# Entering and leaving the last stage row by row: between the last row's feed-forward steps, and inside its recurrence and expert loop

## The chip, the cores and the metric

One core of a Trainium2 chip runs the whole program in one launch. The metric is device time in microseconds, the median of a few runs; lower is better. Five engines work beside each other, each in the order of its own queue: TensorE (PE, its weight loads shown as PEld), VectorE (DVE), ScalarE (ACT), GpSimd (POOL) and SyncE (SP), which here only issues DMAs. They meet at semaphores alone.

## The reference

The input is 4 rows of 512 tokens with 128 channels. A first block (layer norm, an RWKV time mix and channel mix) and six layers of windowed attention with gated feed-forward come first; then a last stage, on the normed sum of both:

```python
xn = _layernorm(x, axis=-1)
x = x + _L1_attn_ref(xn, ...) + _L1_ffn_ref(xn, ...)

# _L1_attn_ref: gated linear attention, 4 heads, dk = 16, dv = 32
gk = log_sigmoid(x @ Wgk1 @ Wgk2 + bgk2) / 16
S = exp(gk_t)[..., None] * S + k_t[..., None] * v_t[..., None, :]      # over the tokens
o_t = einsum('bhk,bhkv->bhv', q_t, S) * dk ** -0.5
o = o * rsqrt(mean(o * o) + EPS) * gw * silu(x @ Wg);  return o @ Wo

# _L1_ffn_ref: 8 experts, the two best of each token, softmax over their two logits
for e in range(8):
    out = out + gate[:, e:e + 1] * (gelu(tokens @ w1[e].T) @ w2[e].T)
```

## The kernel before

Everything is kept with channels on the 128 partitions and tokens along the free axis; a row is a tile of 128x512. The six layers are one long loop over units (`un`), a unit being half of a group of four heads of one row; 24 rows (6 layers by 4) pass through it, and each engine has its own copy of that loop with its own order. A row's output projection, norm and feed-forward (`project_out`, `mean`, `spread`, `gate`, `up`, `down` on TensorE; `centred`, `normed_row`, `gated`, `result` on VectorE; `gelu` on ScalarE) run as `row_work` in the units of the next row. The last row (number 23) has no next row, so the loop goes on for 13 units (`LAST`) that hold only its steps.

Then comes the last stage, for all four rows at a time. VectorE adds the residual (`fin_sum`), all engines make the layer norm (`layer_norm(3 * B, 4 * B)`), TensorE makes the gate, low-rank decay, k, q, v and router logits of every row (L657 to L676), ScalarE the sigmoid, the softplus (L976 to L980) and the decay, VectorE the low halves of k, q and the decay (k, q and the decay are each held as a high and a low half, so that a fast matmul can repeat them), the routing (`max`, `max_index`) and the gates of the experts. Eight groups of four 128x128 transposes turn the expert weights (L689). The weights are loaded once the last row is done (SP, L382).

The loop of recurrence and experts has B x DK = 64 steps t, 16 for each row, one for each index of dk. At step t TensorE repeats one k, one decay and one q over the 128 partitions (`repeat_k(t)` L699 into bank 0, `repeat_decay(t-1)` L706 into bank 1, `repeat_q(t-2)` L713 into bank 2); VectorE makes `kv(t)` (L1366), the scan over the tokens `scan(t-1)` (L1373) and `qs(t-2)` (L1381); POOL adds the result to `go` (L1560). Beside that, 32 pairs of row and expert m run: on even t TensorE does `expert_in(t/2)` (L720), two halves into banks 3 and 4 or, for odd m, 5 and 6; on odd t `expert_out(t//2 - 1)` (L730) into bank 7. ScalarE's queue is, for m = 0 to 31: `expert_gated(m-1)` (L1016, four copies out of bank 7 scaled by the gates), then the two gelus of m (L1028). POOL sums (`expert_sum`). What sets the order around the change are these queues and two waits in `expert_in` and `expert_out`:

```python
def expert_in(m):
    for h in range(2):
        if m >= 2:
            pe.wait_ge(z["eh_act"], 2 * (m - 2) + h + 1)
        pe.matmul(bank[3 + 2 * (m % 2) + h][:, :], ...)
def expert_out(m):
    pe.wait_ge(z["eh_act"], 2 * m + 2)
    if m: pe.wait_ge(z["ey_act"], m)
```

After the loop the four rows leave together: mean square of `go` (`mean_square`, L755), its reciprocal root on ScalarE, `gated_norm` on VectorE, `gla_out` (L761), `add_gla` (L1397), transposes to tokens (L776), the sum with the experts (L1407) and four output DMAs.

Of the kernel before, what the change touches and what calls it, by code (L numbers as in the profile page):

```python
# [14 lines left out]
NTOK = B * T  # L15
# [11 lines left out]
FIRST, LAST = -4, NU + 2 * UNITS - 3  # L27
# [22 lines left out]
PRE = 3  # L50

NORMED = [(0, 0), (0, 1), (0, 2), (1, 0), (0, 3), (1, 1), (1, 2), (1, 3)] + [(i, c) for i in (2, PRE) for c in range(B)]

# [20 lines left out]
def place_of(i, c):  # L74

    return NORMED.index((i, c)) + 1

# [18 lines left out]
def program(nc, x, params, lparams, w_tk, w_tv, w_tr, w_ck, w_cv, w_cr, wqkv, wo, w1, w2,  # L96
# [3 lines left out]
    with ctx:  # L100
# [42 lines left out]

        wraw = take(3 * INNER)
# [4 lines left out]
        rot_s = take(4 * T).rearrange("p (k t) -> p k t", k=4)  # L149
# [6 lines left out]
        qbd = take(2 * 2 * 2 * T).rearrange("p (s p2 h t) -> p s p2 h t", s=2, p2=2, h=2)  # L156
        kb = take(2 * 2 * (WIN + T)).rearrange("p (s p2 t) -> p s p2 t", s=2, p2=2)
# [3 lines left out]
        qst = take(2 * T).rearrange("p (a t) -> p a t", a=2)  # L161
        kst = take(2 * T).rearrange("p (a t) -> p a t", a=2)
        sqb = take(4 * T).rearrange("p (x a t) -> p x a t", x=2, a=2)


        pts = take(4 * 2 * 128).rearrange("p (j k c) -> p j k c", j=4, k=2)
# [11 lines left out]
        hh = take(3 * T).rearrange("p (j t) -> p j t", j=3)  # L178

# [26 lines left out]
        at[0] = phase_at  # L206
        xn2 = take(NTOK).rearrange("p (b t) -> p b t", b=B)

        gwk_s, gwq_s, gwv_s, gwg2_s, gwg_s, gwo_s = (take(128) for _ in range(6))
        gwg1_s = take(LR)  # L210
        vt = take(NTOK).rearrange("p (b t) -> p b t", b=B)
        egk = take(NTOK).rearrange("p (b t) -> p b t", b=B)
        gs = take(NTOK).rearrange("p (b t) -> p b t", b=B)
        go = take(NTOK).rearrange("p (b t) -> p b t", b=B)
        kvb = take(2 * T).rearrange("p (x t) -> p x t", x=2)
        sst = take(2 * T).rearrange("p (x t) -> p x t", x=2)
        tmp = take(2 * T).rearrange("p (x t) -> p x t", x=2)
        zb = take(T)
        g1s = take(T)
        az = take(2 * T).rearrange("p (x t) -> p x t", x=2)  # L220
        rt_s = take(E)
        top8 = take(TILES * 8).rearrange("p (m e) -> p m e", m=TILES)
        lg = take(TILES * 8).rearrange("p (m e) -> p m e", m=TILES)
        topi = ctx.enter_context(nc.sbuf_tensor("topi", [128, TILES * 8], mybir.dt.uint32))
        topf = take(TILES * 8).rearrange("p (m e) -> p m e", m=TILES)
        gate = take(TILES * 8).rearrange("p (m e) -> p m e", m=TILES)
        gpart = take(TILES * 8).rearrange("p (m e) -> p m e", m=TILES)
        gw12 = take(3 * TILES).rearrange("p (x m) -> p x m", x=3)
        iot = take(E)

        end_at = at[0]
        at[0] = 5 * 1024
        ew1_s = take(E * 2 * C).rearrange("p (e h c) -> p e h c", e=E, h=2)
        ew2_s = take(E * H2).rearrange("p (e f) -> p e f", e=E)
        assert at[0] <= phase_at
        at[0] = end_at
        w1t = take(E * H2).rearrange("p (e f) -> p e f", e=E)
        w2t = take(E * 2 * C).rearrange("p (e h c) -> p e h c", e=E, h=2)
        otok = take(NTOK).rearrange("p (m c) -> p m c", c=C)
        ht = take(2 * 2 * T).rearrange("p (s h t) -> p s h t", s=2, h=2)  # L240
# [7 lines left out]
        def group(names):  # L248
# [21 lines left out]
                  "gv_mm gv_copy gg_mm gg_dve gg_act "  # L270
                  "rk_mm rg_mm rq_mm kv_dve scan_dve qs_dve oadd gsq_act gms_mm gl_act gr_act gn_dve go_mm x1_dve "
# [5 lines left out]
        def _(sp):  # L277
# [61 lines left out]

            def load_weights(n, u):  # L340
                layer, b = n // B, n % B
                if b == 1 and u == 0 and layer + 1 < DEPTH:
                    need(sp, p["split"], piece(layer, 3, V))
                    load_qkv(layer + 1)
                if b == 0 and u == 2 and 0 < layer < DEPTH:
# [30 lines left out]
            need(sp, p["fres_dve"], ROWS)  # L376
            for dst, src in ((gwk_s[:, 0:64], gwk), (gwk_s[:, 64:128], gwk), (gwq_s[:, 0:64], gwq), (gwq_s[:, 64:128], gwq),
                             (gwg2_s[0:LR, 0:64], gwg2), (gwg2_s[0:LR, 64:128], gwg2), (gwv_s, gwv), (gwg1_s, gwg1),
                             (gwg_s, gwg), (gwo_s, gwo), (rt_s, router_t),
                             (ew1_s, ew1.rearrange("e (h p) c -> p e h c", p=128)),  # L380
                             (ew2_s, ew2.rearrange("e p f -> p e f"))):
                sp.dma_start(dst, src).then_inc(z["fin_in"], 16)  # L382
# [8 lines left out]
        def _(pe):  # L391
# [3 lines left out]
            def layer_norm(first, last):  # L395
                for j in range(first, last):
# [6 lines left out]
                    src = {0: accv, 1: xv, 2: rwx, PRE: accv}[i]  # L403
# [247 lines left out]

            pe.wait_ge(z["fin_sum"], B)
            layer_norm(3 * B, 4 * B)
            pe.wait_ge(z["fin_in"], 16 * 13)
            for b in range(B):
                pe.wait_ge(s["ln_out"], after(place_of(PRE, b)))
                pe.matmul(bank[b][:, :], gwg_s, xn2[:, b, :], start=True, stop=True).then_inc(z["gg_mm"], 1)  # L657
            for b in range(B):
                if b:
                    pe.wait_ge(z["g1_copy"], b)  # L660
                pe.matmul(bank[6][0:LR, :], gwg1_s, xn2[:, b, :], start=True, stop=True).then_inc(z["g1_mm"], 1)
                if b:
                    pe.wait_ge(z["kp_lo"], b)
                pe.matmul(bank[4][:, :], gwk_s, xn2[:, b, :], start=True, stop=True).then_inc(z["kp_mm"], 1)
                pe.wait_ge(z["g1_copy"], b + 1)
                if b:
                    pe.wait_ge(z["z_copy"], b)
                pe.matmul(bank[7][:, :], gwg2_s[0:LR, :], g1s[0:LR, :], start=True, stop=True).then_inc(z["z_mm"], 1)
                if b:
                    pe.wait_ge(z["qp_lo"], b)  # L670
                pe.matmul(bank[5][:, :], gwq_s, xn2[:, b, :], start=True, stop=True).then_inc(z["qp_mm"], 1)
                pe.wait_ge(z["gg_dve"], b + 1)
                pe.matmul(bank[b][:, :], gwv_s, xn2[:, b, :], start=True, stop=True).then_inc(z["gv_mm"], 1)

            for m in range(TILES):
                mm = pe.matmul(bank[6][:, 8 * m:8 * m + 8], xn2[:, m // 4, 128 * (m % 4):128 * (m % 4) + 128], rt_s,  # L676
                               start=True, stop=True)
            mm.then_inc(z["lg_mm"], 1)

# [960 lines left out]
```

## Time and profile before

| what | us |
|---|---|
| median of 3 runs (2137.58 to 2138.28) | 2137.89 |
| the profiled execution, device time | 2132.16 |
| its span, first to last instruction | 2130.3 |
| TensorE / VectorE / ScalarE / POOL busy in the span | 1901.8 / 1591.1 / 1332.0 / 1240.3 |
| granted TensorE clock, mean over the span | 0.971 |

The profile is one execution. The windows view gives each engine's busy time in a stretch; busy TensorE is modelled from its pipeline, so a full share need not be its peak. In the timeline a bracket tells how long the engine was idle before an instruction and what released it. Matmuls of fp32 data run as two passes, so one `matmul` of the code is a pair of rows (x2).

### The profile page before, as it was taken

Reading aid. Unit: us, or ns where it says so; the run is one execution under the profiler, and the core shown is the slowest. Engines: PE = TensorE matmul, PEld = TensorE weight load, DVE = VectorE, ACT = ScalarE, POOL = GpSimd, SP = SyncE. Lnnn points to the kernel's source line nnn. Section 1 sums busy time; section 2 is a strip of 40 time slices with the busy share of each in tenths; the row PEclk is TensorE's granted clock in tenths of the full one; section 3 lists DMA queues with packets and bytes.
Section 4 is the critical chain, followed back from the end, with each engine's and each line's share of the span. In section 5 each row is a group of like instructions: output and inputs, shape, how many; then the busy total and the mean of one; then the engine's idle time right before and its main releaser. Section 6 shows DMA issues by size and latency. Waiting matters only on the chain.

```text
span 2130.3 us, 59295 instructions
## 1 busy us (share of the span) xinstructions
PE 1901.8 (89%) x24176; PEld 1226.0 (58%) x24176; DVE 1591.1 (75%) x2353; ACT 1332.0 (63%) x2323; POOL 1240.3 (58%) x1085
## 2 busy tenths in 40 slices
PE   6176899999999999999999999989999999788997
PEld 3034656666566666666666666656666666425774
DVE  3846778777777777777877887778778777447997
ACT  4354676666666676667666766666667666555444
POOL 1755665675556766557755577556675655202764
PEclk9688999999999999999999999999999999989999
DMA  3003444434543345434453344444444443210000
GB/s 122 0 0 74 116 114 105 99 94 109 132 103 94 97 112 136 103 94 98 111 135 97 94 101 111 121 101 99 103 97 105 114 102 92 57 46 1 1 1 21
DMA packets 110937, 187.12 MB, mean 88 GB/s; under 512 B 25678, under 2 KB 43724, under 8 KB 109772
## 3 DMA queue, kind: packets, MB, share of 16 engines
q1 hardware_dynamic: 110668, 183.32, 34.2%
q8 instruction: 195, 3.19, 0.7%
q14 instruction: 74, 0.61, 0.1%
HBM read 21.76 MB, written 1.05 MB: 11 GB/s over the span
## 4 chain that ended last, share of the span: by engine, by line
PE 57%; ACT 18%; DVE 10%; issue 6%; DMA 4%; POOL 3%; SPq 2%; ACTq 0%; DVEq 0%; POOLq 0%
PE bank L551 9%; PE bank L562 8%; PE bank L495 6%; PE bank L522 6%; ACT arena L899 4%; DMA arena<-xres 3%; DVE arena L1204 3%; PE bank L472 3%; PE bank L470 3%; PE bank L471 3%; ACT arena L893 2%; PE bank L730 2%; PE bank L720 2%; ACT arena L874 2%; PE bank L526 2%
## 5 line engine op out<-in xcount | busy, mean ns | idle before, releaser
L1204 DVE SCALAR_TENSOR_TENSOR arena<-bank,arena 128x512 f32<-128x512 f32 x768 | 515.9, 734 | 1.8 <-ACT arena L875 1.3
L1421 POOL TENSOR_TENSOR arena<-arena 128x512 f32<-128x512 f32 x192 | 243.9, 1270 | 286.5 <-ACT arena L875 286.5
L1431 POOL TENSOR_TENSOR arena<-arena 128x512 f32<-128x512 f32 x192 | 246.9, 1286 | 281.2 <-DVE arena L1204 281.2
L905 ACT ACTIVATE arena<-bank 128x512 f32<-128x512 f32 x192 | 114.7, 597 | 346.8 <-PE bank L551 346.8
L551 PEld LDWEIGHTS bank<-arena 128*64 128x64 f32 x6144 | 196.2, 138 | 200.2 <-ACT arena L899 122.3
L1218 DVE TENSOR_REDUCE arena<-bank 128x8 f32<-128x512 f32 x192 | 132.2, 689 | 236.7 <-PE bank L526 236.7
L551 PE MATMUL bank<-arena 128*64 128x64 f32 x6144 | 222.9, 226 | 52.2 <-ACT arena L899 52.2
L522 PEld LDWEIGHTS bank<-arena 128*32 128x32 f32 x12288 | 181.1, 110 | 146.4 <-issue 144.7
L1432 POOL TENSOR_TENSOR arena<-arena 128x512 f32<-128x512 f32 x192 | 257.5, 1341 | 0.0
L1212 DVE SCALAR_TENSOR_TENSOR arena<-bank,arena 128x1024 f32<-128x1024 f32 x192 | 233.7, 1217 | 17.4 <-POOL arena L1432 10.9
L1436 POOL TENSOR_TENSOR arena<-arena 128x512 f32<-128x512 f32 x192 | 200.5, 1044 | 64.1 <-DVE arena L1228 64.1
L495 PE MATMUL bank<-arena,blocks_s 128*128 128x512 f32 x384 | 220.5, 657 | 11.1 <-POOL arena L1421 11.1
L899 ACT ACTIVATE arena<-bank 64x512 f32<-64x512 f32 x384 | 225.1, 586 | 3.0 <-PE bank L534 0.8
L874 ACT ACTIVATE arena<-bank 128x512 f32<-128x512 f32 x192 | 115.1, 599 | 174.6 <-PE bank L472 173.2
L1226 DVE TENSOR_REDUCE arena<-arena 128x8 f32<-128x512 f32 x192 | 131.4, 685 | 109.6 <-ACT arena L893 109.5
L522 PE MATMUL bank<-arena 128*32 128x64 f32 x12288 | 212.2, 221 | 0.0
L470 PE MATMUL bank<-xs_hi,wq_hi 128*128 128x512 f32 x384 | 188.8, 492 | 1.9 <-DVE acc L1184 1.6
L562 PE MATMUL bank<-arena 128*128 128x512 f32 x384 | 176.8, 593 | 0.7 <-ACT arena L905 0.7
L472 PE MATMUL bank<-xs_lo,wq_hi 128*128 128x512 f32 x384 | 152.0, 396 | 0.0
L471 PE MATMUL bank<-xs_hi,wq_lo 128*128 128x512 f32 x384 | 151.3, 394 | 0.0
L880 ACT ACTIVATE arena<-bank,consts 128x512 f32<-128x512 f32 x192 | 132.0, 687 | 15.8 <-PE bank L495 15.8
L1221 DVE TENSOR_TENSOR arena<-bank,arena 128x512 f32<-128x512 f32 x192 | 132.7, 691 | 6.6
(244 smaller groups left out, 3763.4 us busy)
## 6 DMA issues: line engine op xcount, KB each, us to landing
arena<-arena SPq DMA_DIRECT2D x384, 128.0 KB, 2.3
arena<-arena SPq DMA_DIRECT2D x768, 64.0 KB
arena<-arena SPq DMA_DIRECT2D x96, 384.0 KB, 3.5
arena<-in_wqkv SPq DMA_DIRECT2D x6, 1536.0 KB, 7.6
arena<-arena SPq DMA_DIRECT2D x96, 96.0 KB, 3.6
arena<-in_wo SPq DMA_DIRECT2D x6, 512.0 KB, 4.8
xraw<-xres SPq DMA_DIRECT2D x24, 128.0 KB, 3.2
arena<-xres SPq DMA_DIRECT2D x24, 128.0 KB, 3.2
```

The costliest lines, as they stand in the source:

```text
L470: pe.matmul(o, w_at(wq_hi), hi, start=True, stop=False)
L472: return pe.matmul(o, w_at(wq_hi), lo, start=False, stop=True)
L495: pe.matmul(bank[2][:, :], blocks_s[:, :], sqs[:, i % 2, :], start=True, stop=True).then_inc(p["n2_mm"], 1)
L522: pe.matmul(bank[5][WIN * hd:WIN * hd + WIN, at_:at_ + 64], qbd[:, pi % 2, hd // 2, hd % 2, t0:t0 + WIN], kb[:, pi % 2, hd // 2, t0:t0 + 2 ...
L551: mm = pe.matmul(o[:, j // 2, :, j % 2, :], vb[:, pi % 2, 1 - j % 2, 2 * hf + j // 2, DH * hd:DH * hd + DH], pts[:, j, :, WIN * hd:WIN * h ...
L562: mm = pe.matmul(bank[3][:, :], wo_s[:, k, :], ot[:, k, :], start=(k == 0), stop=(k == 7))
L899: ins = act.activation(pts[rows, :, k, :], bank[6][rows, :].rearrange("p (j c) -> p j c", j=4), ACT.Copy)
L1204: ins = dve.scalar_tensor_tensor(t4[:, o, :], bank[a][:, :], lp[:, pi // GROUPS // B, gain:gain + 1], rot_s[:, at_ + t, :], ALU.mult, ALU. ...
L1212: dve.scalar_tensor_tensor(turned, bank[2][:, None, :].to_broadcast([128, 2, T]), RN_MAX, turned, ALU.min, ALU.mult).then_inc(p["scale_dve ...
L1421: pool.tensor_tensor(sqs[:, i % 2, :], sqb[:, i % 2, 0, :], sqb[:, i % 2, 1, :], ALU.add).then_inc(p["sqadd"], 1)
L1431: pool.tensor_tensor(dst[:, 0, :], t4[:, 0, :], t4[:, 1, :], ALU.subtract)
L1432: pool.tensor_tensor(dst[:, 1, :], t4[:, 2, :], t4[:, 3, :], ALU.add).then_inc(p["rotadd"], 1)
```

## The change

Rows 0 to 2 enter the last stage one by one, between the feed-forward steps of row 23; the long loop over units ends 12 units earlier (`LAST` = `NU + 1`), and what its tail held is now, with the entry, an order written out by hand on each engine. Row 3 enters, and rows 0 to 2 leave, as `aside(t)` (or `aside(m)` on ScalarE) within the 64 steps of the loop; only row 3 leaves behind it. For that: the weights are loaded during layer 5's second row; the residual sum (`final_sum`), the norm's last product (`closing_normed`), the repeating matrix `sel` (`selection`) and `gated_norm` are POOL's; the sigmoid of the gate is made of Exp, Ln, Exp, so that it needs no table of its own; routing and gates are made per row; tiles of the stage lie over buffers of the layers; and banks 5 and 6 belong to the asides, so that `expert_in` has banks 3 and 4 alone. The core of the diff:

```diff
-FIRST, LAST = -4, NU + 2 * UNITS - 3
+FIRST, LAST = -4, NU + 1
...
# TensorE: the order by hand, then the loop
+            last = ROWS - 1
+            for t in range(4):
+                turned(t)
+            closing_mean(0)
+            project_out(last, (5, 6, 7))
+            for t in range(4, 8):
+                turned(t)
+            closing_mean(1)
+            closing_spread(0)
+            mean(last)
+            low_rank(0)
+            gla_k(0)
+            closing_spread(1)
+            spread(last)
+            decays(0)
+            gla_q(0)
+            down(last - 1)
+            gla_v(0)
+            gate(last, 0)
+            gate(last, 1)
+            gate(last, 2)
+            closing_mean(2)
+            gla_gate(0)
+            logits(0)
+            low_rank(1)
+            gla_k(1)
+            closing_spread(2)
+            decays(1)
+            gla_q(1)
+            up(last, 0)
+            up(last, 1)
+            gla_v(1)
+            gla_gate(1)
+            logits(1)
+            up(last, 2)
+            low_rank(2)
+            gla_k(2)
+            down(last)
+            decays(2)
+            gla_q(2)
+            gla_v(2)
+            gla_gate(2)
+            logits(2)
...
             def expert_in(m):
                 q, e = m // E, m % E
                 for h in range(2):
-                    if m >= 2:
-                        pe.wait_ge(z["eh_act"], 2 * (m - 2) + h + 1)
-                    pe.matmul(bank[3 + 2 * (m % 2) + h][:, :], w1t[:, e, 128 * h:128 * h + 128], xn2[:, q, :],
+                    if m:
+                        pe.wait_ge(z["eh_act"], 2 * (m - 1) + h + 1)
+                    pe.matmul(bank[3 + h][:, :], w1t[:, e, 128 * h:128 * h + 128], xn2[:, q, :],
                               start=True, stop=True).then_inc(z["eh_mm"], 1)
...
+            def mean_square(b):
+                pe.wait_ge(z["gsq_act"], b + 1)
...
+            def aside(t):
+
+                enters = {1: closing_mean, 4: closing_spread, 7: low_rank, 8: gla_k, 9: decays, 11: gla_v, 12: gla_q,
+                          14: logits, 15: gla_gate}
+                if t in enters:
+                    enters[t](B - 1)
+                b, step = t // DK - 1, t % DK
+                if not 0 <= b < B - 1:
+                    return
+                if step == 5:
+                    mean_square(b)
+                if step == 10:
+                    gla_out(b)
+                if step == 12:
+                    to_tokens(b)
...
# ScalarE: the order by hand, behind eight copies of turned weights
+            gelu(last)
+            closing_square(2)
+            sigmoid(0)
+            logits_out(0)
+            k_high(1)
+            closing_rstd(2)
+            softplus(1)
...
# ScalarE: within the loop over m, behind the gelus of m
+            def aside(m):
+
+                if m == 1:
+                    closing_square(B - 1)
+                if m == 4:
+                    k_high(B - 1)
+                if m == 6:
+                    gla_v_out(B - 1)
+                    q_high(B - 1)
+                if m == 7:
+                    logits_out(B - 1)
+                b, step = m // E - 1, m % E
+                if 0 <= b < B - 1 and step == 2:
+                    squared(b)
+                leaves = 0 <= b < B - 1 and step == 3
+                if not leaves and m not in (2, 8):
+                    return
+                act.preload_act_table_set("natural_log_exp_and_others")
+                if m == 2:
+                    closing_rstd(B - 1)
+                    second_gate(2)
+                if m == 8:
+                    softplus(B - 1)
+                    sigmoid(B - 1)
+                if leaves:
+                    gla_rstd(b)
+                if leaves and b == 0:
+                    decay(B - 1)
+                    second_gate(B - 1)
+                act.preload_act_table_set("gelu_and_others")
...
# VectorE: within the loop, behind qs(t - 2)
+                enters = {2: closing_centred, 8: low_rank, 10: k_low, 11: decay_in, 14: q_low, 16: gate_in, 18: log_decay,
+                          19: gate_out, 20: route, 24: decay_low, 25: gates}
+                if t == 0:
+                    gates(1)
+                    route(2)
+                if t == 6:
+                    gates(2)
...
# POOL
+                if un == NU - 6:
+                    final_sum(0)
+                if un == NU - 2:
+                    final_sum(1)
...
+                if t == 4:
+                    closing_normed(B - 1)
+                if b and t % DK == 6:
+                    gated_norm(b - 1)
             expert_sum(B * E - 1)
+            gated_norm(B - 1)
```

## Rows read from the trace of the kernel before

**Rows 1.** Windows: us, each engine's busy us (instructions), granted clock, DMA share, GB/s

```profile
1884.70:1939.50 54.80, 44.56 (x129) 19.39 (x129) 30.92 (x91) 35.81 (x61) 0.33 (x8) 0.88 0.16 45
1949.30:2106.00 156.70, 155.10 (x800) 110.17 (x800) 148.21 (x185) 67.24 (x189) 109.64 (x92) 1.00 0.00 1
...
1900.00:1925.00 25.00, 21.59 (x44) 5.97 (x42) 15.41 (x24) 18.98 (x31) 0.00 (x0) 1.00 0.00 1
```

**Rows 2.** Timeline of one loop period: start, us, instruction [idle before, releaser]

```profile
1964.56 1.95 PE L730 MATMUL bank<-arena 128*128 128x128 f32 x16
...
1966.55 1.15 ACT L1016 ACTIVATE arena<-bank,arena 128x128 f32<-128x128 f32 x4 [2.96 <-PE bank L730]
...
1967.04 1.88 PE L720 MATMUL bank<-arena 128*128 128x512 f32 x4
...
1967.56 1.10 ACT L1028 ACTIVATE arena<-bank 128x512 f32<-128x512 f32 x2
```

**Rows 3.** Chain of waits that ended last, in the loop: start, us, engine

```profile
1952.10 1.72 PE bank L720 x4
1954.58 1.78 PE bank L730 x16
```

**Rows 4.** Groups in the loop: busy us, mean ns | idle before, releaser

```profile
L1560 POOL TENSOR_TENSOR arena<-arena 128x512 f32<-128x512 f32 x59 | 75.5, 1279 | 44.5 <-DVE arena L1381 44.5
...
L1016 ACT ACTIVATE arena<-bank,arena 128x128 f32<-128x128 f32 x124 | 35.5, 369 | 96.1 <-PE bank L730 96.1
```

**Rows 5.** Timeline: the first and the last of the 32 expert_out

```profile
1949.34 1.95 PE L730 MATMUL bank<-arena 128*128 128x128 f32 x16
...
2106.04 1.95 PE L730 MATMUL bank<-arena 128*128 128x128 f32 x16
```

**Rows 6.** Timeline of the entry: table load, sel, weight issue, softplus, matmul pairs

```profile
1878.00 1.28 ACT L925 ACT_TABLE_LOAD   x1
...
1879.30 3.83 ACT L960 ACTIVATE wq_hi<-ident_s 64x2048 fp32r<-64x2048 f32 x2
...
1884.69 0.82 SPq L382 DMA_DIRECT2D arena<-in_gwk  x2
...
1908.52 0.63 ACT L976 ACTIVATE arena<-arena 128x512 f32<-128x512 f32 x1 [1.97 <-DVE arena L1320]
...
1909.54 1.03 PE L661 MATMUL bank<-arena 128*16 128x512 f32 x2
...
1909.85 0.72 ACT L980 ACTIVATE arena<-arena,consts 128x512 f32<-128x512 f32 x1
...
1910.50 1.12 PE L664 MATMUL bank<-arena 128*128 128x512 f32 x2
```

**Rows 7.** Timeline ahead of the loop: gelu, last copy, means, transposes, routing, gates, kv

```profile
1837.56 1.83 ACT L923 ACTIVATE arena<-bank,arena 128x512 f32<-128x512 f32 x3
...
1854.51 0.60 ACT L905 ACTIVATE arena<-bank 128x512 f32<-128x512 f32 x1 [2.48 <-PE bank L551]
...
1887.24 2.07 PE L404 MATMUL bank<-acc,mean_s 128*128 128x512 f32 x2 [3.37 <-DVE acc L1297]
...
1932.47 6.10 PE L689 MATMUL bank<-ident_s,arena 128*128 128x128 f32 x28 [1.20 <-ACT arena L991]
...
1933.00 1.19 DVE L1337 MAX8 arena<-arena 128x8 f32<-128x8 f32 x16
...
1936.68 0.18 DVE L1343 TENSOR_TENSOR arena<-arena 128x16 f32<-128x16 f32 x1
...
1939.34 0.17 DVE L1345 TENSOR_SCALAR arena<-arena 128x16 f32<-128x16 f32 x1 [2.48 <-ACT arena L1000]
...
1941.43 0.69 DVE L1366 TENSOR_TENSOR arena<-bank,arena 128x512 f32<-128x512 f32 x1
```

**Rows 8.** Timeline of the way out: transposes to tokens, sums with the experts

```profile
2123.89 1.91 PE L776 MATMUL bank<-ident_s,acc 128*128 128x128 f32 x16
...
2124.70 2.47 DVE L1407 TENSOR_TENSOR arena<-arena,bank 128x512 f32<-128x512 f32 x4
```

More of the change, by code:

```diff
@@ new lines, in low_rank, with gla_k @@
+            def low_rank(b):
+                pe.wait_ge(s["ln_out"], after(closed(b)))
+                if b == 0:
+                    pe.wait_ge(p["sub_dve"], NU)
+                else:
+                    pe.wait_ge(z["lg_copy"], b)
+                pe.matmul(bank[5][0:LR, :], gwg1_s, xn2[:, b, :], start=True, stop=True).then_inc(z["g1_mm"], 1)
+            def gla_k(b):
+                if b == 0:
+                    pe.wait_ge(p["o_out"], NU)
+                else:
+                    pe.wait_ge(z["qp_lo"], b)
+                pe.matmul(bank[6][:, :], gwk_s, xn2[:, b, :], start=True, stop=True).then_inc(z["kp_mm"], 1)
@@ new lines, in decays, with gla_q, gla_v @@
+            def decays(b):
+                pe.wait_ge(z["g1_copy"], b + 1)
+                pe.matmul(bank[5][:, :], gwg2_s[0:LR, :], g1s[0:LR, :], start=True, stop=True).then_inc(z["z_mm"], 1)
+            def gla_q(b):
+                pe.wait_ge(z["kp_lo"], b + 1)
+                pe.matmul(bank[6][:, :], gwq_s, xn2[:, b, :], start=True, stop=True).then_inc(z["qp_mm"], 1)
+            def gla_v(b):
+                pe.wait_ge(z["z_copy"], b + 1)
+                pe.matmul(bank[5][:, :], gwv_s, xn2[:, b, :], start=True, stop=True).then_inc(z["gv_mm"], 1)
@@ new lines, in logits_out, with second_gate @@
+            def logits_out(b):
+                act.wait_ge(z["lg_mm"], b + 1)
+                act.activation(lg[:, 4 * b:4 * b + 4, :], bank[5][:, 0:32].rearrange("p (m e) -> p m e", e=8), ACT.Copy) \
+                   .then_inc(z["lg_copy"], 1)
+            def second_gate(b):
+                act.wait_ge(z["route"], 2 * b + 1)
+                act.activation(gw12[:, 0, 4 * b:4 * b + 4], gw12[:, 0, 4 * b:4 * b + 4], ACT.Exp).then_inc(z["route"], 1)
+            last = ROWS - 1
+            for t in range(4):
+                weights_out(t)
@@ new lines, in _ @@
+            closing_square(0)
+            for t in range(4, 8):
+                weights_out(t)
+            closing_square(1)
+            closing_rstd(0)
+            centred_square(last)
+            k_high(0)
+            closing_rstd(1)
+            row_rstd(last)
+            softplus(0)
+            q_high(0)
+            gla_v_out(0)
+            decay(0)
+            gelu(last)
[4 more added lines that the diff above has]
+            closing_rstd(2)
@@ L1006, in expert_gated @@
+            softplus(1)
+            q_high(1)
+            gla_v_out(1)
+            decay(1)
+            sigmoid(1)
+            logits_out(1)
+            second_gate(0)
+            k_high(2)
+            softplus(2)
+            q_high(2)
+            gla_v_out(2)
+            decay(2)
+            sigmoid(2)
+            logits_out(2)
+            second_gate(1)
             def expert_gated(m):
@@ new lines, in _ @@
+            last = ROWS - 1
+            closing_centred(0)
+            residual(last)
+            closing_centred(1)
+            centred(last)
+            low_rank(0)
+            k_low(0)
+            decay_in(0)
+            normed_row(last)
+            result(last - 1)
+            q_low(0)
+            log_decay(0)
+            closing_centred(2)
+            decay_low(0)
+            gate_in(0)
+            low_rank(1)
+            gate_out(0)
+            k_low(1)
+            decay_in(1)
@@ L1360, in kv @@
+            q_low(1)
+            gated(last, 0)
+            gated(last, 1)
+            log_decay(1)
+            gate_in(1)
+            gated(last, 2)
+            decay_low(1)
+            route(0)
+            gate_out(1)
+            low_rank(2)
+            k_low(2)
+            result(last)
+            decay_in(2)
+            q_low(2)
+            log_decay(2)
+            gate_in(2)
+            decay_low(2)
+            gates(0)
+            route(1)
+            gate_out(2)
             def kv(t):
```

526 lines of the change are left out of this document (298 added, 228 removed).

## Prediction

> **What bounds the kernel now.** I read the windows by stage first, then one period of the loop in the timeline, then the chain of waits, and last the single rows that price each step.
>
> ScalarE's last copy of the last attention unit starts at 1854.51 us [rows 7]; what runs before that stays as it is. Behind it come four stages: the last row's feed-forward steps alone, up to 1884.7, where SP issues the last stage's weights [rows 6]; the entry of the four rows into the last stage, 54.8 us with ScalarE 35.8 and TensorE 44.6 busy [rows 1]; the loop; and the way out. The first matmul of the first and of the last `expert_out` stand at 1949.34 and 2106.04 us [rows 5]: (2106.04 - 1949.34) / 31 = 5.055 us for each period of two steps t.
>
> In the loop TensorE is 155.1 of 156.7 us busy and VectorE 148.2 [rows 1]; the chain there alternates between `expert_in` (1.72 us) and `expert_out` (1.78 us) [rows 3], with the three matmuls `repeat_k`, `repeat_decay`, `repeat_q` between: from 1952.10 + 1.72 to 1954.58 is 0.76. So TensorE bounds the loop, VectorE close behind. ScalarE is less than half busy and waits 96.1 us for L730, the last matmul of `expert_out` [rows 4].
>
> What the reader must see in [rows 2] is ScalarE's order. When `expert_out` ends, ScalarE runs `expert_gated` (1966.55), then the two gelus (1967.56). These gelus are those of the expert *before* the one that TensorE starts at 1967.04: by the code `expert_gated(m-1)` stands ahead of `gelu(m)`, and `expert_out(m-1)` comes at t = 2m+1, one step after `expert_in(m)`. That is harmless only because `expert_in` alternates between two pairs of banks and so waits for the gelus of m-2.
>
> **The change part by part.**
>
> *Two banks instead of four.* Banks 5 and 6 go to the asides, so `expert_in(m)` now waits for each half of `gelu(m-1)`, which runs after `expert_gated(m-2)`, which needs `expert_out(m-2)`: the step just ahead of `expert_in(m)` on TensorE. The work that ran side by side becomes a ring. Its length: end of `expert_out` to `expert_gated` 0.04; to the first gelu 1.01 [rows 2]; that gelu 0.62 (the two take 1.10 together); release 0.05; `expert_in` from its weight load 1.98 (a released pair takes 1.12 [rows 6], the second pair 0.86); repeats 0.76; `expert_out` 1.78. Sum 6.24, say 6.25. The three repeats of the even step lie in ScalarE's 1.7 us and cost nothing. 31 x (6.25 - 5.055) = **+37.0 us**. Bounds 6.15 to 6.45 (with 0 to 0.35 us of wait ahead of `repeat_q`), +34 to +43. VectorE needs some 4.8 us a period and is now covered.
>
> *TensorE's asides.* On odd t they follow `expert_out` and lie in the same 1.7 us. On even t they stand between `expert_in` and `expert_out`, inside the ring: `closing_spread`, `gla_k`, `gla_q`, and `gla_out` three times, each 0.96 us (L661 to L664 [rows 6]), `logits` 0.9 (half the matmuls of an `expert_out`), `to_tokens` three times 0.5 (a quarter of L776 [rows 8]): **+8.2 us**. `mean_square` (t = 21, 37, 53) waits for `squared`, which ScalarE issues behind `expert_gated` and both gelus: end of `expert_out` + 0.04 + 1.01 + 1.10 + 0.63 + 0.05 = 2.8, then its own 1.12 and the repeats, 0.76, that are queued behind it: `expert_in` streams at 4.7 where the ring alone has it at 2.0, **+2.8 three times, 8.4 us**. `gla_v` (t = 11) waits for VectorE's `decay_in` of the same step: +0.8; `gates` at t = 25 holds VectorE 2.05 us, of which some +0.7 shows.
>
> *ScalarE's asides.* A period leaves ScalarE 6.25 - 1.01 - 1.10 = 4.1 us. The aside at m = 2 is two table loads of 1.28, Ln and Exp: 4.1, hidden. m = 8: two loads, softplus 2.05 (L976 to the end of L980 [rows 6]), sigmoid as three functions 2.0: 6.6, **+2.5**. m = 11: 5.3, **+1.2**. m = 19 and 27: 3.9, hidden. The asides together: 8.2 + 8.4 + 1.5 + 3.7 = **+21.8 us** (bounds 12, if the stalls overlap, to 33, if each is half as long again).
>
> The row shows that a table load holds ScalarE 1.28 us and that the next instruction starts 1.30 us after it (1878.00 and 1879.30 [rows 6]). The Trainium skill ("ScalarE: Activation LUTs", What ACT_TABLE_LOAD costs) adds about 1.38 us of drain, 2.66 us for each switch, which speaks against five asides with two switches each; the trace shows no such drain. By that figure, as an estimate, the five asides would cost some 13 us more.
>
> *The head.* TensorE comes free at 1854.5. In the new order it transposes eight groups of expert weights (0.9 each: 28 matmuls, seven groups, in 6.1 [rows 7]), makes two means and one spread (0.96 each) and ends `project_out` (2.6): 1867.2. Ln and Exp behind `closing_square(1)`, then `closing_normed` on POOL (1.28 [rows 4]): 1870.4, where `low_rank(0)` starts. Ten pairs and `down` (2.6): 1882.6; ScalarE's decay of row 0 ends beside it at about 1882. `gelu` with its two table loads 4.4 (1.83 for the three [rows 7]), a square, sigmoid 2.0, logits: ScalarE is at 1889.4, and `low_rank(1)`, with all of TensorE's queue behind it, waits for that from 1885 on. Row 1: three pairs at between 0.96 and 2.07 each (the clock at its lower level, as after a like wait at 1887.24 [rows 7]; I take 1.5) 4.5, rstd 1.35, softplus 2.05, q and v 1.5, then `q_low`, two `gated` and `log_decay` in VectorE's order 2.0 (part beside), decay 1.3, sigmoid and logits 2.3: 1904.7. Row 2 likewise: two pairs and `down` 6.5, decays and softplus 3.8, q and log 2.0, decay and sigmoid 3.3: 1920.3; then `gates(0)` (2.05, L1345 to the first `kv`), `route(1)` 1.5 (an estimate: the sixteen tiles take 3.9, L1337 to L1343; four take a quarter and the fixed part) [rows 7], `gate_out` 0.7, partly beside: the first `kv` of the loop comes at 1924.1 instead of 1941.43 [rows 7]. From there to the first `expert_out` were 7.9 us; `gates(1)` and `route(2)`, 3.6 us, now stand behind `kv(0)` on VectorE, 1.3 of them in a wait that is there already: 10.2, so 1934.3 instead of 1949.34: **-15.0 us**. Bounds: TensorE's own sum in these lists is some 46 us (loop from 1901, -38); all pairs at the lower clock, -6. The row that I am nearest to is the entry of before, where 54.8 us hold 35.8 of ScalarE [rows 1]: it is a chain, not a sum.
>
> *Moved at no cost.* `selection` goes from ScalarE (3.83 us [rows 6]) to POOL, which is idle there; two `final_sum` (1.28 each) and twelve weight loads (0.41 us an issue [rows 6]) go into units of the last rows. On SP the next unit's placement of q and k is queued behind two issues, 0.8 us, covered by its wait for `scale`; uncovered, 0 to 5 us; I take 0.
>
> *The way out.* From the end of the last `expert_out` (2106.04 + 1.95 = 2107.99 [rows 5]) to the span's end at 2130.3 were 22.3 us. Now one row: gated, table load and square 3.1, mean square 1.1 to 2.1, Ln and Exp 1.4, two products on POOL 2.6 (0.7 each on VectorE before), `gla_out` 1.1 to 2.1, add, transposes and sum 2.1, and from the last VectorE instruction (2127.2 [rows 8]) to the end 3.1: 15.5, **-6.8 us** (-5 to -8).
>
> **The sum.** 37.0 + 21.8 - 15.0 - 6.8 = +37.0 us on a span of 2130.3 in an execution of 2132.16: 2169. The median of the runs, 2137.89, is 5.7 above that execution; on it 2137.9 + 37.0 = **2175 us**.
>
> **The rivals.**
> 1. *The two banks cost no wait.* ScalarE is mostly idle, and if the gelus of m-1 were done when `expert_in(m)` is due, the 37.0 go, the stalls at `mean_square` and ScalarE's overruns (12.1) with them: 9.7 - 21.8 = -12, **2126 us**, faster. It decides at a period of 5.055 + 12.1/31 = 5.45 us. Against it: the row in which `expert_in` starts 0.52 us ahead of those gelus [rows 2]. Chance 0.05; and 0.02 that the asides then all count: 2139, no change.
> 2. *TensorE falls to its lower clock in the loop.* The ring leaves it idle about 1 us in 6. At the lower level (1.2 GHz; a released pair took 2.07 at 1887.24 [rows 7], not 1.12) `expert_in` doubles (+1.7), repeats and `expert_out` add 0.2 to 2.5: 31 x 1.9 to 4.2 = 59 to 130 more, **2234 to 2305 us**. Against it: from 1900 to 1925 us TensorE had like gaps at 21.6 of 25 us busy, and the granted clock was 1.00, the level of 2.4 GHz [rows 1]. Chance 0.05. The Trainium skill ("TensorE: Matmul & The Clock Gate", HAM oscillation) tells of a loop that falls back at each wait; that window bears it out only for longer waits, as the one ahead of 1887.24.
> 3. *The head packs to TensorE's own sum*: 23 us less, **2152 us**. Against it: three waits of TensorE for ScalarE's in-order list. Chance 0.05.
> 4. *Each table switch costs ScalarE double.* Two more times 1.28 in each of the five asides: 2.6 at m = 2, 8 and 11, and 3.9 + 2.6 - 4.1 = 2.3 at m = 19 and 27, 12.3 in all, **2187 us**. Against it: the 1.30 us above. Chance 0.05.
>
> **How the numbers follow.** The forecast, a loop longer by the ring, has 0.78. Its own bounds: head -6 to -25, asides 12 to 33, ring 34 to 43; not all at one end, 2154 to 2198, which also holds rival 4 and leaves out rivals 1 to 3 (0.17) and little of the forecast. This kernel's measurement can tell about 0.2% (4.3 us) from no change. Faster 0.05 (rival 1), same 0.02, slower 0.93.
>
> **What would show it.** In the trace of after: first to last `expert_out` 212 to 218 us apart, periods without asides 6.2 to 6.3, TensorE waiting for gelu ahead of `expert_in` (now 31 waits of some 1 us), VectorE no longer full; the loop's first `kv` near 1924, the first `expert_out` near 1934; some 15 us behind the last. The prediction is wrong if plain periods stay near 5.1, or if the first `kv` comes before 1905.

## The result, and the profile after

The changed kernel takes 2177.73 us (median of 4 runs, 2171.53 to 2181.24) against 2138.09 us beside it (4 runs, 2137.58 to 2138.84): ratio 1.0182, 95% interval 1.0158 to 1.0206, so **slower by 39.6 us**; forecast were 2175. Its profiled execution took 2181.24 us, span 2179.4, mean granted clock 0.969.

The two profiled executions are 49.1 us apart in span, but the stage itself only 45.1. The stage begins behind the last matmul of the last attention unit, L551 before and L571 after; the last start in each row below is that matmul. First the kernel before, then the kernel after, from the view of one line's instructions (nanoseconds minimum/median/maximum, first and last start):

```profile
L551 PE MATMUL bank<-arena x6144: 222/222/369, 205.2 to 1854.2; 128*64 128x64 f32 x199
```

```profile
L571 PE MATMUL bank<-arena x6144: 222/222/370, 204.2 to 1858.2; 128*64 128x64 f32 x199
```

From there on, by the first and last `expert_out` ([rows 5] and the rows of after that follow below):

| stretch | before | after | difference | forecast |
|---|---|---|---|---|
| last attention matmul to the first `expert_out` | 95.1 | 78.4 | -16.7 | -15.0 |
| first to last `expert_out` | 156.7 | 224.1 | +67.4 | +58.8 |
| last `expert_out` to the end of the span | 24.3 | 18.7 | -5.6 | -6.8 |
| sum | 276.1 | 321.2 | **+45.1** | +37.0 |

The timeline of after, TensorE: the first (cut off by the window's end) and the last `expert_out`:

```profile
1936.64 0.61 PE L833 MATMUL bank<-arena 128*128 128x128 f32 x4
...
2160.73 1.95 PE L833 MATMUL bank<-arena 128*128 128x128 f32 x16
```

One plain period of the loop, after (timeline; it answers to [rows 2], where L1016, L720, L1028 and L730 are here L1189, L821, L1247 and L833):

```profile
2052.96 1.95 PE L833 MATMUL bank<-arena 128*128 128x128 f32 x16
...
2054.94 1.14 ACT L1189 ACTIVATE arena<-bank,arena 128x128 f32<-128x128 f32 x4 [4.07 <-PE bank L833]
...
2055.95 1.10 ACT L1247 ACTIVATE arena<-bank 128x512 f32<-128x512 f32 x2
...
2056.62 1.98 PE L821 MATMUL bank<-arena 128*128 128x512 f32 x4 [0.91 <-ACT arena L1247]
...
2058.04 0.79 PE L800 MATMUL bank<-wq_lo,wq_hi 128*128 128x512 f32 x1
...
2059.14 1.61 PE L833 MATMUL bank<-arena 128*128 128x128 f32 x13
```

In [rows 2] `expert_in` starts half a microsecond ahead of the gelus beside it; here it starts 0.67 us behind the first of them, and the bracket says that they released it. The period is 2059.14 - 2052.96 = 6.18 us. ScalarE does not gain by it: it now stands idle 4.07 us ahead of each `expert_gated` (2.96 before). The ring leaves both engines waiting for each other in turn.

The loop as a whole, after: windows view (columns as in [rows 1]; the loop, and in the second row one plain period), and groups in the loop (as [rows 4]):

```profile
1936.60:2161.30 224.70, 186.87 (x852) 123.71 (x851) 163.45 (x231) 92.46 (x222) 120.23 (x100) 0.95 0.02 4
...
2053.00:2059.20 6.20, 5.29 (x28) 3.60 (x27) 4.82 (x7) 2.12 (x6) 3.82 (x4) 1.00 0.00 0
```

```profile
L821 PE MATMUL bank<-arena 128*128 128x512 f32 x120 | 63.4, 654 | 20.1 <-ACT arena L1247 20.1
...
L1637 DVE TENSOR_TENSOR arena<-bank,arena 128x512 f32<-128x512 f32 x61 | 42.1, 690 | 51.0 <-PE bank L800 49.7
...
L1189 ACT ACTIVATE arena<-bank,arena 128x128 f32<-128x128 f32 x124 | 35.3, 368 | 135.5 <-PE bank L833 135.2
...
L843 PE MATMUL bank<-arena,blocks_s 128*128 128x512 f32 x6 | 6.2, 1141 | 8.2 <-ACT arena L1197 8.2
```

TensorE, full before, is busy 186.9 of 224.7 us; `expert_in` waits 20.1 us for gelu and `mean_square` (L843) 8.2 us for its square. The loop's granted clock, 1.00 before, is 0.95, though a plain period has 1.00: the lower clock sits in the periods with asides, and it is a part of what these cost beyond the forecast; waits that were not foreseen are the other. Three of the 31 periods show both. (The period of m runs from `expert_out(m-1)` to `expert_out(m)`.)

**m = 3, 11.79 us.** Timeline of after:

```profile
1950.35 0.19 ACT L1139 ACTIVATE arena<-arena 128x4 f32<-128x4 f32 x1
1950.52 1.27 POOL L1836 TENSOR_TENSOR arena<-arena 128x512 f32<-128x512 f32 x1 [0.87 <-ACT arena L1094]
...
1950.57 1.24 DVE L1576 TENSOR_SCALAR arena<-arena 128x4 f32<-128x4 f32 x1 [2.27 <-ACT arena L1139]
...
1953.83 0.69 DVE L1637 TENSOR_TENSOR arena<-bank,arena 128x512 f32<-128x512 f32 x1
...
1954.66 0.47 PE L800 MATMUL bank<-wq_lo,wq_hi 128*128 128x512 f32 x1 [1.79 <-DVE arena L1637]
...
1956.67 3.33 PE L821 MATMUL bank<-arena 128*128 128x512 f32 x4
```

VectorE's `gates(2)` (L1576 and what follows) is queued at t = 6. It needs the Exp of `second_gate(2)` (L1139), which ScalarE runs in the aside of m = 2, behind a table load and `closing_rstd`. VectorE waits 2.27 us, then works 3.3 us on the gates, and `kv(7)` (1953.83) is queued behind them; TensorE waits for that. When it comes back, `expert_in` takes 3.33 us instead of 1.98.

**m = 9 and 10.** Timeline of after: the aside of m = 8, what follows it up to `mean_square` in the period of m = 10, and, in the last row, `mean_square` in that of m = 18; then the windows of three stretches, behind the waits of m = 3, 9 and 10 (the columns of [rows 1]):

```profile
1993.68 1.28 ACT L1225 ACT_TABLE_LOAD   x1
...
1994.97 0.63 ACT L1112 ACTIVATE arena<-arena 128x512 f32<-128x512 f32 x1
...
2000.27 1.14 ACT L1189 ACTIVATE arena<-bank,arena 128x128 f32<-128x128 f32 x4
...
2001.95 3.78 PE L821 MATMUL bank<-arena 128*128 128x512 f32 x4 [1.22 <-ACT arena L1247]
...
2006.81 2.59 PE L833 MATMUL bank<-arena 128*128 128x128 f32 x16
...
2012.13 1.22 PE L843 MATMUL bank<-arena,blocks_s 128*128 128x512 f32 x1 [2.72 <-ACT arena L1197]
...
2070.00 2.08 PE L843 MATMUL bank<-arena,blocks_s 128*128 128x512 f32 x2 [2.72 <-ACT arena L1197]
```

```profile
1956.70:1960.00 3.30, 3.30 (x6) 1.36 (x5) 2.42 (x4) 0.00 (x0) 2.26 (x3) 0.54 0.00 0
...
2001.95:2007.00 5.05, 5.05 (x8) 2.70 (x9) 3.31 (x18) 0.44 (x1) 1.85 (x2) 0.50 0.00 0
2012.10:2014.20 2.10, 2.07 (x3) 1.04 (x4) 0.00 (x0) 0.00 (x0) 0.00 (x0) 0.50 0.00 0
```

The aside of m = 8 takes ScalarE from 1993.68 to 2000.27, 6.59 us, as forecast (6.6). But in all three places TensorE, kept waiting (1.79 and 0.66 us at m = 3; 0.86, 0.66 and 1.22 at m = 9; 2.72 at m = 10), goes on at the lower of its two levels, 0.50 to 0.54 of full speed.

### The profile page after: what moved, and what is told of

It is laid out like the page before. It is cut to its first block, busy times and chain, and to the rows that moved or that the text cites. A ratio compares the mean times of both kernels' runs of the same rounds, so it can differ in the third digit from the quotient of the medians.

```text
span 2179.4 us, 59183 instructions
## 1 busy us (share of the span) xinstructions
PE 1912.7 (88%) x23984; PEld 1230.2 (56%) x24176; DVE 1590.7 (73%) x2371; ACT 1344.0 (62%) x2343; POOL 1262.7 (58%) x1103
## 4 chain that ended last, share of the span: by engine, by line
PE 56%; ACT 20%; DVE 10%; issue 6%; DMA 4%; SPq 2%; POOL 2%; ACTq 0%; another core or an unknown queue 0%; POOLq 0%; DVEq 0%
PE bank L571 9%; PE bank L582 7%; PE bank L515 6%; PE bank L542 6%; PE bank L490 4%; ACT arena L1016 4%; DMA arena<-xres 3%; DVE arena L1416 3%; PE bank L821 3%; PE bank L492 3%; PE bank L491 3%; ACT arena L1010 2%; PE bank L833 2%; ACT arena L991 2%; ACT arena L992 2%
## 5 line engine op out<-in xcount | busy, mean ns | idle before, releaser
L571 PEld LDWEIGHTS bank<-arena 128*64 128x64 f32 x6144 | 196.7, 139 | 200.1 <-ACT arena L1016 122.0
L571 PE MATMUL bank<-arena 128*64 128x64 f32 x6144 | 223.3, 226 | 51.9 <-ACT arena L1016 51.9
L1016 ACT ACTIVATE arena<-bank 64x512 f32<-64x512 f32 x384 | 224.9, 586 | 3.0 <-PE bank L554 0.8
L542 PE MATMUL bank<-arena 128*32 128x64 f32 x12288 | 211.6, 221 | 0.0
```

Of the source, the lines that this page charges most:

```text
L542: pe.matmul(bank[5][WIN * hd:WIN * hd + WIN, at_:at_ + 64], qbd[:, pi % 2, hd // 2, hd % 2, t0:t0 + WIN], kb[:, pi % 2, hd // 2, t0:t0 + 2 ...
L571: mm = pe.matmul(o[:, j // 2, :, j % 2, :], vb[:, pi % 2, 1 - j % 2, 2 * hf + j // 2, DH * hd:DH * hd + DH], pts[:, j, :, WIN * hd:WIN * h ...
L1016: ins = act.activation(pts[rows, :, k, :], bank[6][rows, :].rearrange("p (j c) -> p j c", j=4), ACT.Copy)
```

## The experiments

Times are medians; the kernel before, run beside them, took 2134.99 us for e1 to e4, 2137.47 for e5, e7, e8 and e9, and 2135.71 for e10. "Stage" is the time from the last attention matmul to the end of the span: 276.1 us before, 321.2 after. My theory: the ring costs what its period says, the asides the rest. The rivals: the long loop comes from the asides alone, or from lost clock, and not from the two banks.

**e1_gelu_first: undo the ring by ScalarE's order alone.** Two banks stay.

```diff
 for m in range(B * E):
-    if m:
-        expert_gated(m - 1)
     for h in range(2):
         ...                      # the two gelus of m
+    if m:
+        expert_gated(m - 1)
     aside(m)
```

> The changed kernel with one exchange in ScalarE's loop: the two gelus of m stand ahead of expert_gated(m-1). The two banks and every aside stay. Theory (ring): gelu(m) then needs only expert_in(m), the ring of expert_out, expert_gated, gelu and expert_in is open, plain periods fall from 6.18 us back to 5.0 to 5.2, and the loop loses 31 x 1.1 = 34 us less what the asides cost more once TensorE and VectorE are full again (up to 8): 2140 to 2152 us. Rival A (the asides' own work and their waits make the loop longer, not the ring): plain periods stay near 6.2 and the time within 5 us of 2178. Rival B (the lower TensorE clock in the loop): the granted clock of the loop rises and matmuls get shorter with no fall of ScalarE's wait for expert_out.

Measured: 2152.79 us, ratio 1.0067 (1.0048 to 1.0086); plain periods 5.07 us; first to last `expert_out` 190.7 us, 33.4 less than after. Two rows of one period (timeline of e1; L1245 is the gelu): the first half's gelu starts while `expert_in` still runs, and TensorE does not wait for it.

```profile
2049.45 1.88 PE L821 MATMUL bank<-arena 128*128 128x512 f32 x4
...
2050.51 0.60 ACT L1245 ACTIVATE arena<-bank 128x512 f32<-128x512 f32 x1 [0.47 <-PE bank L821]
```

So the two banks cost nothing where gelu(m) stands ahead of `expert_gated(m-1)`. The longest periods left are 11.36 us (m = 3), 8.33 (m = 5), 7.69 (m = 9), 7.94 or 7.95 three times (`mean_square`) and 10.13 (m = 12).

**e2_before_two_banks: the kernel before, with only the banks of the change.**

```diff
-if m >= 2:
-    pe.wait_ge(z["eh_act"], 2 * (m - 2) + h + 1)
-pe.matmul(bank[3 + 2 * (m % 2) + h][:, :], ...)
+if m:
+    pe.wait_ge(z["eh_act"], 2 * (m - 1) + h + 1)
+pe.matmul(bank[3 + h][:, :], ...)
 ...                              # and the gelu reads bank[3 + h]
```

> The kernel before with one part of the change alone: expert_in has banks 3 and 4 only and waits for the gelus of m-1; no aside, the entry and the way out as before. Theory (ring): plain periods go from 5.055 to 6.18 us as in the changed kernel, the loop from 156.7 to about 190 us (30 periods of 6.18 and a last one without expert_in), the time to 2138 + 33 = 2171 us, bounds 2167 to 2175. Rival A (the asides make the loop longer): within 5 us of 2138.

Measured: 2174.94 us, ratio 1.0166 (1.0132 to 1.02); every period 6.18 or 6.19 us, first to last `expert_out` 190.0 us, +33.3. Its timeline has the row of after without any aside; windows of e2 show the clock at full level throughout:

```profile
2056.39 1.98 PE L720 MATMUL bank<-arena 128*128 128x512 f32 x4 [0.92 <-ACT arena L1028]
```

```profile
1960.00:2150.00 190.00, 161.03 (x801) 110.16 (x800) 148.15 (x185) 67.21 (x189) 110.32 (x92) 1.00 0.00 1
```

The ring alone makes the kernel before nearly as slow as the whole change.

**e7_two_banks_gelu_first: e2 with the order of e1.**

```diff
 # e2's banks, and in ScalarE's loop:
-    if m: expert_gated(m - 1)    # ahead of the gelus of m
+    if m: expert_gated(m - 1)    # behind them
```

> The kernel before with the two banks of e2_before_two_banks and, in ScalarE's loop, the two gelus of m ahead of expert_gated(m-1). Theory (the two banks cost time only through the order in which ScalarE's queue closes the ring): the period goes back to 5.0 to 5.1 us and the time to that of the kernel before, within 6 us; from the last attention unit's matmuls (L551) to the end of the span again some 276 us, 309 in e2. Rival (two banks are too few in any order): periods stay above 5.5, the time 14 us or more above the kernel before.

Measured: 2137.2 us, ratio 1.0003 (0.999 to 1.0017), first to last `expert_out` 156.7 us as before, stage 2140.1 - 1865.3 = 274.8. With e2 this settles the ring: four banks hide an unlucky queue order, and a better order needs only two.

**e3_square_later: `mean_square` at step 7 instead of 5**, one `expert_out` later, so that its square is ready.

```diff
-                if step == 5:
+                if step == 7:
                     mean_square(b)
```

> The changed kernel with mean_square of a leaving row moved on TensorE from step 5 to step 7 of the next row's sixteen, one expert_out later. Theory (the stall at mean_square is TensorE waiting for a square that ScalarE has queued behind expert_gated and two gelus): the three periods of 10.1 to 10.8 us fall to 6.2 or 6.3, 3 x 3.9 = 11.8 us less, the time 2166 to 2169. Rival (mean_square costs its own 2.1 us at the lower clock wherever it stands): 6 us less at the most, 2172 or more.

Measured: 2170.41 us, ratio 1.0159 (1.0129 to 1.019); first to last `expert_out` 211.6 us, 12.5 less than after, where the theory has 11.8; the median lies between the theory's 2166 to 2169 and the rival's 2172. The periods that held `mean_square` fall to 6.18 or 6.19 us, and the pair (timeline of e3) takes half of what it took:

```profile
2016.62 1.02 PE L843 MATMUL bank<-arena,blocks_s 128*128 128x512 f32 x2
```

The matmuls are the same; without the wait of 2.72 us ahead of them TensorE keeps its upper level.

**e4_gates_later: `gates(2)` at t = 12 instead of 6.**

```diff
-                if t == 6:
+                if t == 12:
                     gates(2)
```

> The changed kernel with gates(2) on VectorE moved from t = 6 to t = 12. Theory (the period of 11.8 us before expert_out(3) is VectorE waiting for second_gate(2), which ScalarE issues behind a table load and the norm's Ln and Exp, with kv(7) queued behind the wait): that period falls to 7 or 7.5 us, 4 to 5 us less in the loop, the time 2172 to 2175. Rival (the period is long because TensorE waits for the norm of row 3 on POOL ahead of low_rank): no change of that period.

Measured: 2176.73 us, ratio 1.0184 (1.0156 to 1.0213). The period of m = 3 falls from 11.79 to 7.06, that of m = 6 rises from 7.08 to 8.24, the loop is 5.6 us shorter. The median, above the 2172 to 2175 that were expected, shows hardly any of it, and the stage does (313.3 against 321.2, of which 2.4 are a head that the edit does not touch): the layers ahead vary by more than that (below).

**e8_logits_first: the head.** The router's copies of rows 0 and 1 move ahead of other ScalarE work, so that `low_rank` of the next row, queued behind them on TensorE, starts earlier.

```diff
             decay(0)
+            logits_out(0)
             gelu(last)
             closing_square(2)
             sigmoid(0)
-            logits_out(0)
...
             gla_v_out(1)
+            logits_out(1)
             decay(1)
             sigmoid(1)
-            logits_out(1)
```

> The changed kernel with two moves in ScalarE's order ahead of the loop: logits_out(0) ahead of gelu(last), logits_out(1) ahead of decay(1). The loop stays as it is. Theory (the head is a chain through TensorE waiting at low_rank(1) and low_rank(2) for a 0.2 us copy that ScalarE has queued behind gelu and sigmoid): from the last attention unit's matmuls to the first kv of the loop 69.7 us become 61 to 64, the time 6 to 9 us less than the changed kernel. Rival (ScalarE's own list sets the head, and TensorE's wait lies beside it): 68 to 70 us, no change.

Measured: 2174.55 us, ratio 1.017 (1.015 to 1.019). `low_rank(1)` (L713) in after, then in e8 (timelines; L1134 is the router's copy):

```profile
1892.52 0.18 ACT L1134 ACTIVATE arena<-bank 128x32 f32<-128x32 f32 x1
1892.85 1.86 PE L713 MATMUL bank<-arena 128*16 128x512 f32 x2 [5.00 <-ACT arena L1134]
```

```profile
1891.06 0.20 ACT L1134 ACTIVATE arena<-bank 128x32 f32<-128x32 f32 x1 [2.28 <-PE bank L745]
...
1891.40 1.02 PE L713 MATMUL bank<-arena 128*16 128x512 f32 x2 [0.38 <-ACT arena L1134]
```

The wait of 5.00 us is gone and the pair takes 1.02 us instead of 1.86. The first `kv` stands 1926.44 - 1863.0 = 63.4 us behind the last attention matmul instead of 1927.85 - 1858.2 = 69.7: the head is a chain through ScalarE's queue. It gives 6.3 us there; the median is only 3.2 us lower, where 6 to 9 were expected.

**e5_three: e1, e3 and e4 together.**

> The changed kernel with three edits at once: gelus ahead of expert_gated (e1), mean_square at step 7 (e3), gates(2) at t = 12 (e4). Theory (the ring and the two stalls are separate): the effects add, from the last attention unit to the end of the span 288.7 of e1 less 8.6 (three stalls of 2.9 at mean_square that e1 still shows) less 5 (the period of 11.4 us that e1 still shows) = 275 us, the length that the kernel before has, and the time within 6 us of it. Rival (with TensorE and VectorE full again, work taken out of a stall comes back elsewhere): 282 or more.

Measured: 2139.29 us, ratio 1.0013 (1.0 to 1.0027); first to last `expert_out` 183.3 us, stage 2138.5 - 1859.0 = 279.5, between the theory's 275 and the rival's 282. Nearly all of the loss is gone, yet nothing is won. The groups of TensorE in its loop say why (L843, L851 and L856 are `mean_square`, `gla_out` and `to_tokens`, each three times):

```profile
L843 PE MATMUL bank<-arena,blocks_s 128*128 128x512 f32 x6 | 3.1, 594 | 0.0
L851 PE MATMUL bank<-arena 128*128 128x512 f32 x6 | 3.1, 592 | 0.0
L856 PE MATMUL bank<-ident_s,acc 128*128 128x128 f32 x12 | 1.8, 273 | 0.0
L732 PE MATMUL bank<-arena 128*128 128x512 f32 x2 | 1.1, 644 | 1.5 <-DVE arena L1535 1.5
```

With the seven other asides of row 3 (1.0 to 1.1 us each) TensorE has 16.2 us more to do in a loop that it already filled ([rows 1]: 155.1 of 156.7). The loop is 183.3 - 156.7 = 26.6 us longer, and most of the other 10 are waits (TensorE idle for 11.1 us of it, 1.6 before); the head gives back 16.9 (95.1 - 78.2) and the end 6.2. So work that filled gaps of the entry and the exit has moved to where there are none.

**e9_all: e5, e8, and `gates(3)` at t = 33 instead of 25.**

> The changed kernel with everything: e5_three, the two moves of e8_logits_first, and gates of row 3 on VectorE at t = 33 instead of 25. Theory: 275 of e5 less 7 (head) less 3 to 4 (the long period ahead of expert_out(12) in e1, 10.1 us): 264 us from the last attention unit to the end, 12 less than the kernel before: faster than it by about 0.5%. Rival (the loop is at the sum of VectorE's instructions, kv, scan, qs and the asides, some 176 us, so that freed waits fill up): 270 or more, within 0.3% of the kernel before.

Measured: 2138.98 us, ratio 1.0013 (1.0001 to 1.0026); stage 2144.3 - 1866.1 = 278.2: the rival's, not the theory's 264. The head gave its 4.8 us (first `expert_out` 73.4 us behind the last attention matmul, 78.2 in e5), the loop took 2.2 more (185.5 us) and the end 1.2. The 2.2 are `gates(3)` itself: the period of m = 16, where it now stands, is 7.17 us instead of 5.08. The period of m = 12, which it left, is still 10.03 us. Timeline of e9:

```profile
2012.23 0.63 ACT L1122 ACTIVATE xs_lo<-arena 128x512 fp32r<-128x512 f32 x1
...
2012.89 1.60 DVE L1547 TENSOR_TENSOR xs_lo<-arena,xs_lo 64x512 fp32r<-64x512 f32 x1 [1.53 <-ACT xs_lo L1122]
...
2015.37 0.47 PE L800 MATMUL bank<-wq_lo,wq_hi 128*128 128x512 f32 x1 [1.59 <-DVE arena L1637]
...
2017.64 2.82 PE L821 MATMUL bank<-arena 128*128 128x512 f32 x4
```

It is `decay_low` (L1547) at t = 24, which waits for ScalarE's copy in the aside of m = 11, with `kv(24)` queued behind it: the pattern of m = 3 again. The slow `expert_in` is the lower clock; in e5, after like waits (1.60 and 0.66 us), it took 1.88 us and `gates(3)` filled the period instead.

**e10_low_later: e9, with `decay_low` at t = 27 and `decay_in` at t = 10.**

```diff
-14: q_low, ... 24: decay_low, 33: gates}       # and 11: decay_in
+14: q_low, ... 27: decay_low, 33: gates}
+if t == 10:
+    k_low(B - 1)
+    decay_in(B - 1)
```

> The changed kernel with all of e9's edits, and two steps of row 3 moved on VectorE: decay_in from t=11 to t=10, decay_low from t=24 to t=27. Theory (what is left of the long periods in e9 are waits in VectorE's queue, on top of TensorE's own asides): the period of m=12, 10.03 us in e9, where decay_low waits for ScalarE's copy of the decays with kv(24) queued behind it, falls to some 6.5, its expert_in back from 2.82 to 1.88 us; the period of m=4, 8.34, where gla_v waits 1.48 us for decay_in, falls to some 6.8; first to last expert_out 180 instead of 185.5 us, from the last attention unit to the end 273 instead of 278.2, about 2134 us, some 0.2% below e9 and level with the kernel before or 0.2% under it. Rival (the loop is bound by the sums of VectorE's and TensorE's instructions, so a wait that goes in one period comes back in the next): first to last expert_out within 2 us of 185.5, 278, about 2139 us.

Measured: 2135.26 us, ratio 0.999 (0.9974 to 1.0006); period of m = 12 6.47 us, of m = 5 (m = 4 in the expectation) 7.09 instead of 8.36; first to last `expert_out` 181.6, stage 2137.2 - 1862.9 = 274.3. The theory held (273 expected): these were waits, not sums. One period grew, that of m = 9, 9.27 us instead of 7.70. TensorE's waits in it are those of e9 (0.76 and 0.66 us for VectorE, then the bracket), but the clock is not: 0.60 from 1992.80 to 1997.10. The same `expert_in`, in e9 and then in e10 (timelines):

```profile
1997.09 1.98 PE L821 MATMUL bank<-arena 128*128 128x512 f32 x4 [0.19 <-ACT arena L1245]
```

```profile
1992.87 3.53 PE L821 MATMUL bank<-arena 128*128 128x512 f32 x4 [0.18 <-ACT arena L1245]
```

The version is level with the kernel before; none that I ran beats it measurably.

## Why the prediction was right, and where its steps missed

**The place was right.** The loop grows by the ring, head and way out give back less. The single steps:

- *Two banks instead of four*: 6.25 us forecast, 6.18 measured; 31 x (6.18 - 5.055) = 34.9 us instead of 37.0. e2 has it alone (+33.3), e1 and e7 take it away by the order that the prediction named as its cause.
- *TensorE's and ScalarE's asides*: **the step that missed**, 67.4 - 34.9 = 32.5 us for 21.8, just inside its bound of 33. Two terms were mis-sized. First, `gates(2)` was not priced: the prediction weighed those at t = 25 alone, and called the aside of m = 2 hidden: it asked only what ScalarE had time for, not who on another engine waits for the Exp inside it. The period of m = 3 is 5.61 us over 6.18, for 0.96 forecast; e4 takes 4.73 of that away. `decay_low` behind the aside of m = 11 is of the same kind (m = 12, 4.05 for about 2.9; e10). Second, the stalls were priced at the upper clock: `mean_square` 4.58 + 3.99 + 3.94 = 12.5 us for 8.4 (4.7 less 2.0 is 2.7, not the 2.8 of its sum), m = 9 4.89 for 2.5. The lower level makes up most of that: each `mean_square` pair takes some 1.06 us longer than in e3, and at m = 9 `expert_in` 3.78 - 1.98 and `expert_out` 2.59 - 1.95 are 2.4, the whole miss. On the other side, 1.65 us less: the last period holds no `expert_in`.
- *The asides with one answer* were near: `closing_spread` 0.85, `gla_out` 0.87 (0.96 forecast), `to_tokens` 0.44 (0.5), `gla_v` with `gla_q` 2.16 (1.76).
- *The head*: the first `kv` was forecast at 1924.1 where the last attention matmul stood at 1854.2, 69.9 us behind it; measured 69.7. The list for row 1 adds to 15.0 us, where the text goes on with 15.3. From that `kv` to the first `expert_out` were 8.8 us instead of 10.2, so it came 78.4 us behind that matmul (80.1 forecast): -16.7 instead of -15.0. e8 confirms the chain.
- *The way out*: -5.6 instead of -6.8. Its pairs run at the lower clock (`mean_square` 2.07, `gla_out` 2.08 us), the upper ends that the prediction gave.
- *Moved at no cost*: no cost shows in these two profiles, though a few us are not excluded. From the issue of layer 5's output weights to the last attention matmul were 245.3 us before and 245.8 after, with the twelve weight loads now in between. In the other profiles the same stretch is 245.7 (e7) and 247.3 (e2) without the loads, 245.4 (e8) to 251.4 (e4) with them.

**The rivals.** *The two banks cost no wait* fell at once. *TensorE falls to its lower clock in the loop* was rightly given little chance for the plain ring (clock 1.00, after waits of 0.91 us), but its half truth was missed: after the long waits it does. The Trainium skill ("TensorE: Matmul & The Clock Gate", HAM oscillation) tells of a loop that falls back at its waits; the trace agrees at the waits of 2.72 us and not at those of 0.91. *The head packs to TensorE's own sum* fell: of its 23 us beyond the forecast the head gave 1.7. *Each table switch costs double* fell: the load at 1993.68 takes 1.28 us and the next instruction starts at 1994.97, and the aside of m = 8 took the 6.59 us that single loads make. The 2.66 us of the Trainium skill ("ScalarE: Activation LUTs", What ACT_TABLE_LOAD costs) are seen nowhere here.

**The total** came out closer than the steps, 2.7 us off, and that is in part luck. By the stage the loss is 45.1 us, 8 more than forecast: +10.7 asides, -2.1 ring, -1.7 head, +1.2 way out. The medians say 39.6. e8, which is after with 6.4 us less in its stage (314.8), came out 36.3 us over the kernel before (0.017 x 2137.47), so some 42.7 for after. The rest may lie ahead of the stage, in code that the experiments share and whose end varies; with one profiled execution of each this is not shown.

## What to carry to other kernels

Before you spare buffers between two engines, write down both queues for one period and look which instance each wait names: here the buffer pair hid that ScalarE ran `expert_gated(m-1)` ahead of `gelu(m)`, and moving `expert_gated` behind the gelus made the two banks free (e7). A step of the bounding engine that is moved into a loop where this engine is full costs its whole own time there, so moving a fill and a drain inside can at best win what they idled (e5: 23 us given back, 27 paid). And for each moved instruction ask who on another engine waits for it, and give the wait two prices, one at each of TensorE's levels.

## What the runs showed of the hardware

- **A stall can cost more than its length.** In after, behind a wait of 2.72 us, or two or three of 0.66 to 1.79 us close together (m = 3 and 9), windows of 2.1 to 5.05 us show a granted clock of 0.50 to 0.54: a pair took 2.08 us instead of 1.02 (e3), an `expert_in` 3.33 to 3.78 instead of 1.98. In the ring, with waits of 0.91 us in each period, it stayed at 1.00. Like waits do not always end alike: behind 0.76, 0.66 and 0.18 or 0.19 us an `expert_in` took 1.98 us in e9 and 3.53 in e10.
- **Tiny VectorE instructions can take as long as a GpSimd one.** In the rows of m = 3, L1576 on 128x4 elements takes 1.24 us and ends at 1951.81, when POOL's L1836 ends (1951.79); elsewhere it takes 0.16 (e4 at 1971.32). It is not each such instruction: a reciprocal beside POOL's next product took 0.18. The Trainium skill ("SBUF — State Buffer", Who interferes with whom) says that VectorE shares one pair of ports with GpSimd under an exclusive lock; the ends of these two instructions agree with it. That the lock is the cause was not tried.
- **Layers that the experiments share end at different times.** The last attention matmul starts between 1854.2 us (before) and 1866.1 (e9), in e7, whose layers are those of before, at 1865.3. Medians carry some of that (the kernel before came out at 2134.99, 2135.71, 2137.47 and 2138.09 us in four sets of runs), and a change behind it is better read from a point in the trace. What makes them vary stays open.
